# Softmax probabilities transposed by DMA from SBUF to SBUF, and a new order of the attention stage

## The edit

- The high and low probabilities lie side by side, block by block, in `p_hl`. Four DMA transposes for each head, issued by SyncE as each of four row blocks is complete, write them transposed to `pT`, which has two halves that alternate by head. The transposes on TensorE and the copies from PSUM on ScalarE and VectorE are gone.
- The product with V of a head is issued two heads after its scores. The next step's key comes first among its projections, and the places of the Wo products, the projections and the updates of x change.
- The normalized rows of three later batches (the last one of the attention, the first two of the mixture) are transposed by DMA as well (`flip_y`).
- q, k and v move to free columns of the weight buffers, k and `pT` get a second buffer, and the loads of the attention weights are issued between the transposes.

```diff
-            p_h, p_l = tmp("p_h", 2 * NP, f16), tmp("p_l", 2 * NP, f16)
-            pT = tmp("pT", 2 * NP, f16)
-            ao_h, ao_l = tmp("ao_h", (GH + 1) * L, f16), tmp("ao_l", (GH + 1) * L, f16)
+            p_hl = tmp("p_hl", 4 * NP, f16)
+            pT = tmp("pT", 2 * 2 * NT * L, f16)
+            ao_h, ao_l = tmp("ao_h", (GH + 2) * L, f16), tmp("ao_l", (GH + 2) * L, f16)
...
+        Q_HOME, V_HOME, K_HOME = U_ATT, U_ATT + GH * L, SLOT1 + U_ATT
+        q_h, q_l = w_h[:, Q_HOME:V_HOME], w_l[:, Q_HOME:V_HOME]
+        v_h, v_l = w_h[:, V_HOME:SLOT1], w_l[:, V_HOME:SLOT1]
+        k_h, k_l = w_h[:, K_HOME:W_COLS], w_l[:, K_HOME:W_COLS]
...
+            def flip_p(G):
+
+                need(eng, pv_ready, G - 1)
+                for qb in reversed(range(NT)):
+                    n = (qb + 1) * P
+                    eng.wait_ge(p_lo, 4 * G + NT - qb)
+                    at = (G % 2) * 2 * NP + 2 * Q_OFF[qb]
+                    to = (G % 2) * 2 * NT * L
+                    eng.dma_start_transpose(
+                        pT[:, to:to + 2 * NT * L].rearrange("p (j q) -> p j q", q=L)[:, 0:2 * (qb + 1), qb * P:(qb + 1) * P],
+                        p_hl[:, at:at + 2 * n]).then_inc(pT_in[G % 2], 16)
+
+            def flip_y(n, b, blocks):
+
+                for t in blocks:
+                    eng.wait_ge(ln_lo, NT * n + t + 1)
+                    for src, dst in ((y_h, yT_h), (y_l, yT_l)):
+                        eng.dma_start_transpose(
+                            dst[:, b * NC * L:(b + 1) * NC * L].rearrange("p (c q) -> p c q", c=NC)[:, :, t * P:(t + 1) * P],
+                            src[:, t * D:(t + 1) * D]).then_inc(y_flipped, 16)
+
+            for it in range(NKV * B):
+                ln = {1: (N_ATT + 3, 3), NKV * B - 2: (N_MIX, 0), NKV * B - 1: (N_MIX + 1, 1)}.get(it)
+                flip_p(GH * it)
+                if it < NKV * B - 1:
+                    later_chunk(it + FIRST_ATT_CHUNK + 5, CH_ATT)
+                if ln:
+                    flip_y(*ln, (0, 1))
+                flip_p(GH * it + 1)
+                if ln:
+                    flip_y(*ln, (2, 3))
+                flip_p(GH * it + 2)
+                flip_p(GH * it + 3)
...
-            def transpose_p(G, h):
-                pb = (h % 2) * NP
-                for i, (bk, kbs) in enumerate(PT_TILES):
-                    pe.wait_ge(p_lo, 4 * G + NT - min(kbs))
-
-                    need(pe, {5: ao_lo, 6: pT_vec, 7: pT_act}[bk], 2 * G if bk == 7 else G)
-                    base = PT_OFF[kbs[0]]
-                    for kb in kbs:
-                        for part, src in enumerate((p_h, p_l)):
-                            for qb in range(kb, NT):
-                                dst = PT_OFF[kb] - base + (part * (NT - kb) + qb - kb) * P
-                                s = pb + Q_OFF[qb] + kb * P
-                                t = nc.tensor.transpose(bank16[bk][:, dst:dst + P], src[:, s:s + P], ident[:, :])
-                    t.then_inc(pT_ready, 1)
-
-            def weigh_v(G, it):
-                v0 = (it % 2) * L
-                pe.wait_ge(pT_act, 2 * G + 2)
-                pe.wait_ge(pT_vec, G + 1)
+            def weigh_v(it, h):
+                G, v0 = GH * it + h, (it % 2) * L
+                pe.wait_ge(pT_in[h % 2], 128 * it + 64 * (h // 2) + 64)
+                need(pe, ao_lo, G)
                 for kb in range(NT):
-                    n = (NT - kb) * P
-                    o = PT_OFF[kb]
+                    o = (h % 2) * 2 * NT * L + 2 * kb * L
                     i = mm3(bank[5][:, kb * P:L], cols(v_h, v0 + kb * P, P), cols(v_l, v0 + kb * P, P),
-                            pT[:, o:o + n], pT[:, o + n:o + 2 * n], kb == 0, kb == NT - 1)
+                            pT[:, o + kb * P:o + L], pT[:, o + L + kb * P:o + 2 * L], kb == 0, kb == NT - 1)
                 i.then_inc(pv_ready, 1)
...
-            def att_step(it, ln, prev=True, following=True):
-
-
-                G, T = GH * it, 5 * it + 3
+            def att_step(it, prev=True, following=True):
+
+
+                T = 5 * it + 3
                 scores(it, 0)
                 pe.wait_ge(rp_read, T - 1)
                 query(it, 2, 0)
                 if prev:
-
-                    yT_there(N_ATT + B - 1 if ln is None else ln - 1)
-                    transpose_p(G - 1, 3)
+                    weigh_v(it - 1, 2)
                 pe.wait_ge(rp_read, T)
                 values(it)
-                if prev:
-                    weigh_v(G - 1, it - 1)
                 scores(it, 1)
                 pe.wait_ge(rp_read, T + 1)
                 query(it, 3, 0)
-                transpose_p(G, 0)
-                pe.wait_ge(v_lo, it + 1)
+                if prev:
+                    weigh_v(it - 1, 3)
+                if following:
+                    yT_there(N_ATT + (it + 1) % B if isinstance(it, int) and it < 2 else N_ATT + B - 2)
+                    pe.wait_ge(w_lo, FIRST_ATT_CHUNK + 4 * ((it + 1) // B) + 4)
+                    pe.wait_ge(v_lo, it + 1)
+                    key(it + 1, 1)
+                scores(it, 2)
                 if prev:
                     att_back(it - 1, 0)
-                weigh_v(G, it)
-                pe.wait_ge(rp_read, T + 2)
+                pe.wait_ge(v_lo, it + 1)
+                weigh_v(it, 0)
+                if following:
+                    pe.wait_ge(rp_read, T + 2)
+                    query(it + 1, 0, 0)
+                else:
+                    y_flip_there(2)
+                    pe.wait_ge(w_lo, N_CHUNKS)
+                    pe.wait_ge(rp_read, T + 2)
+                    mix_base(0, 0)
                 if prev:
                     att_back(it - 1, 1)
-                scores(it, 2)
+                scores(it, 3)
                 if prev:
                     att_back(it - 1, 2)
-                transpose_p(G + 1, 1)
+                weigh_v(it, 1)
                 if following:
-                    if prev:
-                        pe.wait_ge(x_new, X_ATT + NT * (it - 1) + 2)
-                    yT_there(N_ATT + (it + 1) % B)
-                    pe.wait_ge(w_lo, FIRST_ATT_CHUNK + 4 * ((it + 1) // B) + 4)
-                    query(it + 1, 0, 0)
+                    pe.wait_ge(rp_read, T + 3)
+                    query(it + 1, 1, 1)
                 else:
-
-                    pe.wait_ge(x_new, X_ATT + NT * (it - 1) + 2)
-                    yT_there(N_MIX)
-                    pe.wait_ge(w_lo, N_CHUNKS)
-                    mix_base(0, 0)
-                weigh_v(G + 1, it)
-                if ln is not None:
-                    transpose_ln(ln, (0,))
+                    mix_base(0, 1)
...
                 if prev:
                     att_back(it - 1, 3)
...
-            def probs_hi(G, h):
-                act.wait_ge(s_inv, G + 1)
+            def probs_hi(it, h):
+                act.wait_ge(s_inv, GH * it + h + 1)
+                need(act, pT_in[h % 2], 128 * it + 64 * (h // 2))
                 e = (h % 2) * NP
                 for qb in reversed(range(NT)):
-                    s = slice(e + Q_OFF[qb], e + Q_OFF[qb] + (qb + 1) * P)
-                    nc.scalar.activation(p_h[:, s], p_e[:, s], ACT.Copy, scale=sinv[:, (h % 2) * NT + qb:(h % 2) * NT + qb + 1]).then_inc(p_hi, 1)
-
-            def pT_copy(G):
-                for i in (0, 1):
-                    bk, kbs = PT_TILES[i]
-                    o, n = PT_OFF[kbs[0]], sum(2 * (NT - kb) * P for kb in kbs)
-                    act.wait_ge(pT_ready, 3 * G + i + 1)
-                    nc.scalar.activation(pT[:, o:o + n], bank16[bk][:, 0:n], ACT.Copy).then_inc(pT_act, 1)
-
-            def ao_part(G, h, it):
-                act.wait_ge(pv_ready, G + 1)
-                if h == 1:
-                    act.wait_ge(out_ready, X_ATT + NT * it)
+                    n, at = (qb + 1) * P, 2 * (e + Q_OFF[qb])
+                    nc.scalar.activation(p_hl[:, at:at + 2 * n].rearrange("p (k s c) -> p k s c", s=2, c=P)[:, :, 0, :],
+                                         p_e[:, e + Q_OFF[qb]:e + Q_OFF[qb] + n].rearrange("p (k c) -> p k c", c=P), ACT.Copy,
+                                         scale=sinv[:, (h % 2) * NT + qb:(h % 2) * NT + qb + 1]).then_inc(p_hi, 1)
+
+            def ao_part(it, h):
+                act.wait_ge(pv_ready, GH * it + h + 1)
                 nc.scalar.activation(cols(ao_h, ao_at(it, h), L), bank[5][:, :], ACT.Copy, scale=S_A / (S_P * S_Q)).then_inc(ao_hi, 1)
...
+            def att_step(it, ln=None, ln_b=None, norm=None, prev=True, following=True):
                 b, G, T = it % B, GH * it, 5 * it + 3
                 X = X_ATT + NT * (it - 1)
                 last_b = (b + 3) % B
                 maxima(G, 0)
-                if prev:
-                    pT_copy(G - 1)
                 need(dve, rp_lo, T)
                 rotate(T, 0, 0)
                 recip(G, 0)
+                if prev:
+                    ao_part(it - 1, 2)
                 probs_lo(G, 0)
```

(184 more changed lines are left out.)

107 lines of the change are left out of this document (33 added, 74 removed).

## What the kernel has to compute

```python
def layernorm(x): (x - mean(x)) / sqrt(var(x) + 1e-5)

# x: (4, 512, 512) float32
x = x + hgrn(layernorm(x))              # gated linear recurrence, width 512
x = x + ffn(layernorm(x))               # silu(y Wg^T) * (y Wu^T), hidden 2048, then W_down

# grouped-query attention: 16 heads of 128, 4 key/value heads, 4 batches of 512 tokens
y = layernorm(x)
xqkv = y @ Wqkv
q, k = rotary(xq), rotary(xk)           # k, v repeated over 4 query heads
scores = einsum('bqhd,bkhd->bhqk', q, k) * 128 ** -0.5 + causal
probs = softmax(scores, axis=-1)
attn = einsum('bhqk,bkhd->bqhd', probs, v)
x = x + attn.reshape(B, S, 2048) @ Wo

# base projection plus a gated sum of the top 2 of 8 rank-16 updates
x = x + mixture(layernorm(x))
```

## Baseline

| what | value |
|---|---|
| time, median of 3 | 1636.49 us (1636.06 to 1639.36) |
| span of the profiled execution | 1635.0 us |
| TensorE busy | 1526.5 us, 93% of the span |
| VectorE busy | 1049.0 us, 64% |
| ScalarE busy | 701.0 us, 43% |
| GpSimd busy | 277.3 us, 17% |
| main DMA queue | 39.17 MB, 7.1% of the time of 16 DMA engines |
| chain that ended last | TensorE 42%, VectorE 25%, issue 13%, ScalarE 9%, GpSimd 8% |

### Its profile

How to read it: one execution, slowest core, us unless ns; L and a number is a source line. 1 busy time by engine, 2 the same in 40 slices (tenths; PEclk the granted TensorE clock), 3 DMA queues, 4 the chain that set the end, 5 groups by cost and what they waited for, 6 DMA issues and landing times.

```text
span 1635.0 us, 29307 instructions
## 1 busy us (share of the span) xinstructions
PE 1526.5 (93%) x9696; PEld 809.8 (50%) x9696; DVE 1049.0 (64%) x2107; ACT 701.0 (43%) x1434; POOL 277.3 (17%) x230
## 2 busy tenths in 40 slices
PE   6899999999999999997999999999999999988778
PEld 3444444444444444444555555555555555554434
DVE  6788663323333335657787787787778778887763
ACT  4445431211211222326566556565555656556300
POOL 1222200000000000012222222222222222321230
PEclk9999999999999999999999999999999999999879
DMA  6100010100100100000000000000000000000002
GB/s 221 39 20 0 20 39 20 38 19 19 38 19 19 35 16 17 16 17 17 17 3 15 16 16 16 16 16 0 16 16 16 16 16 16 1 17 1 7 27 77
DMA packets 11520, 39.81 MB, mean 24 GB/s; under 512 B 1616, under 2 KB 1616, under 8 KB 11472
## 3 DMA queue, kind: packets, MB, share of 16 engines
q1 hardware_dynamic: 11472, 39.17, 7.1%
HBM read 34.97 MB, written 4.19 MB: 24 GB/s over the span
## 4 chain that ended last, share of the span: by engine, by line
PE 42%; DVE 25%; issue 13%; ACT 9%; POOL 8%; DVEq 1%; DMA 0%; ACTq 0%; SPq 0%; POOLq 0%
PE bank L286 14%; PE bank L288 14%; PE bank L287 14%; POOL r_cos L1324 6%; DVE p_l L1094 4%; DVE bank L1079 4%; DVE r_sin L1070 3%; DVE r_sin L1069 3%; DVE r_cos L1068 3%; ACT p_h L764 3%; ACT p_e L755 2%; DVE x L951 2%; ACT pT L771 1%; DVE ao_l L1106 1%; POOL q_l L1327 1%
## 5 line engine op out<-in xcount | busy, mean ns | idle before, releaser
L286 PE MATMUL bank<-yT_h,w_h 128*128 (+1 forms) x1040 | 398.1, 383 | 14.4 <-DVE u L988 8.2
L287 PE MATMUL bank<-yT_l,w_h 128*128 (+1 forms) x1040 | 398.3, 383 | 0.0
L288 PE MATMUL bank<-yT_h,w_l 128*128 (+1 forms) x1040 | 398.3, 383 | 0.0
L1094 DVE SCALAR_TENSOR_TENSOR p_l<-p_e,sinv,p_h 128x512 f16<-128x512 f32 (+3 forms) x256 | 143.4, 619 | 88.8 <-ACT p_h L764 88.8
L1324 POOL TENSOR_TENSOR r_cos<-r_cos,r_sin 128x512 f32<-128x512 f32 x80 | 101.1, 1264 | 531.3 <-DVE r_sin L1070 531.3
L755 ACT ACTIVATE p_e<-bank,sneg 128x512 f32<-128x512 f32 (+3 forms) x256 | 132.0, 523 | 118.2 <-DVE bank L1079 118.2
L1038 DVE SCALAR_TENSOR_TENSOR gated<-bank,silu_g 128x512 f32<-128x512 f32 x64 | 44.2, 691 | 209.0 <-PE bank L288 208.6
L286 PEld LDWEIGHTS bank<-yT_h,w_h 128*128 (+1 forms) x1040 | 102.5, 99 | 135.2 <-issue 11.2
L722 ACT ACTIVATE silu_g<-bank 128x512 f32<-128x512 f32 x64 | 38.1, 595 | 295.3 <-PE bank L288 295.3
L288 PEld LDWEIGHTS bank<-yT_h,w_l 128*128 (+1 forms) x1040 | 102.6, 99 | 123.9 <-issue 4.2
L287 PEld LDWEIGHTS bank<-yT_l,w_h 128*128 (+1 forms) x1040 | 102.5, 99 | 112.1 <-issue 3.6
(11 more groups left out here) (130 smaller groups left out, 3006.1 us busy)
## 6 DMA issues: line engine op xcount, KB each, us to landing
stage<-w_in SPq DMA_DIRECT2D x21, 768.0 KB, 4.4
stage<-w_in SPq DMA_DIRECT2D x20, 640.0 KB, 3.9
out<-x SPq DMA_DIRECT2D x4, 1024.0 KB, 4.2
x<-x_in SPq DMA_DIRECT2D x3, 1024.0 KB, 9.4
x<-x_in SPq DMA_DIRECT2D x4, 256.0 KB, 3.6
rope_c<-rope_in SPq DMA_DIRECT2D x1, 256.0 KB, 9.8
rope_s<-rope_in SPq DMA_DIRECT2D x1, 256.0 KB, 9.5
stage<-w_in SPq DMA_DIRECT2D x1, 256.0 KB, 5.3
```

The costliest lines, as they stand in the source:

```text
L286: nc.tensor.matmul(dst, ah, bh, start=first, stop=False)
L287: nc.tensor.matmul(dst, ah, bl, start=False, stop=False)
L288: return nc.tensor.matmul(dst, al, bh, start=False, stop=last)
L1094: nc.vector.scalar_tensor_tensor(out=p_l[:, s], in0=p_e[:, s], scalar=sinv[:, (h % 2) * NT + qb:(h % 2) * NT + qb + 1], in1=p_h[:, s], op0 ...
```

## Expected

The prediction took TensorE to bound the attention stage. From 1636.5 us it took off 101 us of transposes and waits and gave back 10 us for new waits and reordering, so 1545 us, range 1515 to 1640 us.

## Timing with the edit

Run time went down by 1.7%.

The change makes the kernel 26 us faster: 1610.63 us (median, 1609.72 to 1611.53) against 1636.8 us for the kernel before in the same rounds, a ratio of 0.9833 with an interval of 0.9822 to 0.9845. The prediction was 1545 us, so it expected 91 us and 26 us came.

What follows compares the result with a forecast made beforehand.

Steps and rivals of the forecast that it cites:

- the plain copies' rate: DMA queue in the attention stage: 655 KB a head at 325 GB/s takes 2 us, hidden by the lag of two heads.
- the slow transpose of 12 to 14 us a head: DMA queue sets the attention stage's pace at a sixth of plain speed, ending near 1700 us; slower overall had 0.23.
- step of 49.05 us: Attention stage before the change: four heads at 12.26 us each, from 53 heads counted in 650 us.
- the first of the prediction: Attention stage: TensorE, busy for 46.99 us of a 49 us window, sets the end.
- 1.11 us of transposes: TensorE, attention stage: the 20 transposes of a head leave it, worth 71 us for 64 heads.
- 0.46 us of waits a head: TensorE, product with V: its waits for copies go, about 30 us in all.
- 101 us in all: TensorE, attention stage: the most that can come off for transposes and waits together, 6.3 us a step.
- a step of 42.7 us: Attention step after the change: VectorE's 39.01 us, less one copy a head, still fit, with little room.
- the term of 10 us: Attention stage: some 10 us given back for VectorE idle time turning into TensorE waits, and for the reordering.

## Review

### Why the prediction was wrong

The forecast was 1545 us, 91 us less than before, and the kernel took 1610.63 us, 26 us less. That lies inside the range of 1515 to 1640 us, but the gain is under a third of the forecast one.

**What was right.** The direction was: the kernel became faster. The transposes and copies did leave TensorE, ScalarE and VectorE, and the DMA did hide them. Without the DMA transposes of the probabilities, all orders kept, the kernel took 1610.33 us, and with them 1610.63 us. In the whole trace after, one matmul waits for a DMA transpose, for 0.8 us. The prediction put the transposes at the plain copies' rate, 2 us a head. The trace after shows 71 GB/s at a DMA share of 0.34, and the run without the transposes 14 GB/s at 0.04, so the transposes used a share of 0.30 for 57 GB/s. With steps of 46.07 us for four heads that is 0.30 x 46.07 / 4 = 3.5 us a head. That fits well inside a head's 11.5 us, so this error moved nothing, and the slow transpose of 12 to 14 us a head, which the prediction feared, did not come. Its step of 49.05 us was a mean over a window with longer late steps, and in the loop a step took 47.98 us, which moved nothing either.

**The step that failed** was the first of the prediction: that TensorE, busy for 46.99 us of a 49 us window, sets the end of the attention stage, so that 1.11 us of transposes and 0.46 us of waits a head, 101 us in all, come off the time. In the kernel before, 12 of the 20 transposes of a head were left out in twelve steps, with every copy, wait and order kept. By the prediction's 1.11 us for 20 transposes that takes 32 us of work from TensorE (its recorded busy time fell by 26.2 us), and the kernel took 1636.03 us, 1.0004 of the kernel before (0.9994 to 1.0013). In 460 us of the loop TensorE's busy time fell by 19.6 us, and its waits grew by as much, from 18.3 to 37.9 us. It was nearly full and still not what set the pace.

**The main cause.** The length of an attention step is set by VectorE's work plus its waits for ScalarE, which itself waits in program order for GpSimd, which waits for VectorE. Before, that was 38.0 us of work and 10.0 us of idle time in a step of 47.98 us. After, it is 33.4 and 12.7 us in a step of 46.07 us. Busy and idle time always add up to the step, so what tells is whom VectorE waited for. Of 460 us before, 88.9 us were waits for ScalarE and GpSimd and 3.0 us for TensorE. After, its three large waits are 117.3 us, all for ScalarE, and none is for TensorE. Moving one operation of ScalarE, the high part of the next weight chunk, ahead of the rotated query that waits for GpSimd removed VectorE's wait of 3.87 us once a step, with the programs of TensorE and VectorE untouched. The kernel then took 1570.43 us, some 40 us less than the change alone (37 us by the ratios to the kernel before), and a step 43.26 us.

That is the test of this cause in the kernel after. In the kernel before, the run with fewer transposes shows that TensorE's work is not what sets the step, and the trace agrees for VectorE's circle: from 860 to 1320 us the chain that ended last runs through VectorE, ScalarE and GpSimd in 1817 pieces, and none of them is a matmul. (TensorE's large share of this chain over the whole kernel comes from elsewhere.) After, the chain passes through TensorE for a part of the step, about 12% of it from 860 to 1320 us.

By contrast three edits aimed at TensorE's longest new wait, 2.3 us once a step for the low part of the product with V, moved little. Taking that part earlier on ScalarE and VectorE gave 1606.95 us, putting a ready query ahead of the waiting product 1611.89 us, and filling the wait with matmuls 1610.58 us. In the first two the wait came back as 28 us in ten steps for the exponentials, where 27.2 us for the low part had been. Filling the wait also brought the granted clock from 0.96 back to 1.00 in a step, and the step stayed at 46.06 us.

**Where the 26 us come from.** VectorE's busy time fell by 4.6 us a step. Four copies of 0.69 us are 2.8 us of it. The rest lies in instructions that stayed: the low part of 512 columns of the probabilities went from 1079 to 752 ns and the operation on the sums of a row from 384 to 170 ns, four times a step each, 1.3 and 0.9 us. The order alone can make or undo this second part, and it is hardly a gain in itself: when the fourth head's split of the product with V was taken earlier in the kernel after, with the layout kept, the two went to a mean of 855 and 301 ns, and the step stayed at 46.06 us. VectorE's idle time grew by 2.7 us. As the programs read, ScalarE's chunk split, two of its splits of the product with V and its exponentials stand behind a rotated query or key that waits for GpSimd in the new order. Of these only the chunk split was tested. The difference of 1.9 us a step, and somewhat less in the steps outside the loop, gives 26.8 us in fifteen steps, from the first low part of the values to the last. The rest of the kernels, ahead of these steps and behind them, takes 903.6 us before and 905.1 us after. That the four copies earned the gain is read from these sums, and no run took the copies alone off VectorE.

**The room on VectorE was judged by the wrong number.** The prediction saw that VectorE's idle time might turn into waits of TensorE and gave back 10 us for it. It set VectorE's busy time, 39 us, against a step of 42.7 us and found that it fits. Its waits for ScalarE and GpSimd belong into that comparison, because they did not shrink when TensorE got less work. The trace of before had them: 52.7 us for the high part of the probabilities, 25.2 us for that of the product with V and 11.0 us for GpSimd in 460 us, beside 3.0 us for TensorE:

```profile
DVE p_l L1094 <- ACT p_h L764: 52.7, 38, 2.2
DVE ao_l L1106 <- ACT ao_h L777: 25.2, 10, 2.5
DVE r_cos L1068 <- POOL q_l L1327: 11.0, 10, 1.1
DVE pT L1101 <- PE bank L434: 3.0, 10, 0.3
```

With 38.0 us of busy time that is some 47.3 us of a step of 47.98 us, so nearly nothing was left for a faster TensorE to take. With the measured gain of 26 us, the term of 10 us for this would have had to be some 75 of the 101 us.

The Trainium skill, in Perfetto Trace Analysis, "Identifying the Most-Contended Engine", names the most-contended engine by its occupancy and says to optimize it first, but for TensorE it calls the busy share of the matmuls a poor measure of headroom and prefers, beside the share of the peak arithmetic, the busy share of the weight loads. The trace agrees: the matmuls' share was 93% before, the weight loads' 50% and VectorE's 64%, and 576 matmuls fewer changed nothing. The same page's "Optimization Strategy" tells one to follow a gap to the instruction that ends it. By that rule the trace agrees, once the gaps followed are VectorE's.

**What stays open.** After the swap, a step of 43.26 us still has VectorE waits for ScalarE, and TensorE waits for VectorE. How far the time would fall with all of them gone was not tried. Nor was the old order run with DMA transposes, so what the lag of two heads alone is worth isn't separated.

### What to carry to other kernels

Before you price the work taken off the busiest engine, take one period of the steady loop and add, for each engine, its busy time and its waits for engines other than the one you relieve. If the sum of one of them is already the period, as VectorE's 47.3 of 47.98 us here, relieving another brings only what it takes off that sum. The sum points at the engine to test, and a run that takes a little work off the other engine is the test. A wait at the head of an in-order program holds back everything behind it, so look for ready work that stands behind it: here one swapped pair of lines brought some 40 us, and the removal of all transposes from TensorE 26 us. A DMA transpose between buffers can be hidden when its consumer comes two heads later.

### What the runs showed of the hardware that was not expected

- After TensorE had stood still for 2.33 us, its granted clock went from 1.00 (2.4 GHz) to 0.50 (1.2 GHz) 0.6 us into the next product, for some 3.4 us. The 12 matmuls of that product took 4.28 us, and the 12 of an earlier product with Wo 2.59 us, as windows after show:

```profile
1128.27:1132.55 4.28, 4.28 (x12) 1.68 (x13) 4.23 (x10) 0.61 (x2) 0.81 (x1) 0.60 0.56 110
1100.27:1102.86 2.59, 2.59 (x14) 1.18 (x13) 2.54 (x6) 2.23 (x5) 0.00 (x0) 1.00 0.00 0
```

- The DMA transposes between buffers ran at 57 GB/s for a share of 0.30, about 190 GB/s of all 16 engines. Plain traffic of the kernel before made 39.17 MB with 7.1% of 1635 us, about 337 GB/s. The Trainium skill, in Advanced Engine Details and Errata, "X-Bar Transpose (TRN2)", holds transposing DMAs to be as fast as regular ones. The measurement differs from it by nearly half, and the measurement decides for this case. The transposes' packets were under 512 bytes and went from SBUF to SBUF, while the plain traffic has packets of up to 8 KB and goes to and from HBM, and no run separates these. Each transpose landed 2.8 us after its issue (median of 256).
- VectorE's low part of 512 columns has two durations. Before, a head's four low parts took either 2.4 or 1.9 us together, and after always 1.9 us, with a mean of 752 ns and not 1079 ns for the form of 512 columns. The forms of 384, 256 and 128 columns hardly changed (607 to 612, 474 to 479 and 341 to 346 ns). It is the order and not the layout: with the layout of after and the fourth head's low part of the product with V taken ahead of the reciprocal, one head of a step was back at 2.39 us and the mean was 855 ns. Why the order does it stays open.
